# A two-layer graph network with LSTM mixing: one statistics instruction for two interleaved graphs, and the engines' orders written out as strings

**Trace summary.** The page is one execution under the profiler, slowest core; times in us unless marked ns, Lnnn a source line. Parts: engine busy times, 40 slices in busy tenths (PEclk is TensorE's granted clock), DMA queues, the critical chain, the costliest instruction groups (busy, mean ns, idle before and its releaser), DMA issues.

```text
span 797.6 us, 15543 instructions
## 1 busy us (share of the span) xinstructions
PE 776.8 (97%) x4964; PEld 533.7 (67%) x4964; DVE 712.5 (89%) x1817; ACT 600.9 (75%) x1195; POOL 105.5 (13%) x115
## 2 busy tenths in 40 slices
PE   8999999999999999999999999999999989999995
PEld 6666777777767777777777677767776556444542
DVE  4787989999999999999999999999999998788996
ACT  4777777777777777777786878687868765698698
POOL 0000000000000000000000000000000100188595
PEclk9999999999999999999999999999999999999998
DMA  5110001010101010101010101010000000145245
GB/s 202 31 50 1 1 28 54 28 53 28 53 28 54 26 53 26 53 26 53 26 53 26 53 26 53 27 53 26 30 27 28 27 27 28 53 159 165 100 184 211
DMA packets 17694, 44.45 MB, mean 56 GB/s; under 512 B 2032, under 2 KB 3184, under 8 KB 17520
## 3 DMA queue, kind: packets, MB, share of 16 engines
q1 hardware_dynamic: 17504, 43.81, 15.3%
q10 hardware_dynamic: 144, 0.07, 0.0%
HBM read 27.09 MB, written 16.78 MB: 55 GB/s over the span
## 4 chain that ended last, share of the span: by engine, by line
PE 82%; DVE 9%; ACT 5%; issue 2%; DMA 1%; POOL 0%; ACTq 0%; DVEq 0%; POOLq 0%
PE gate_bank L967 15%; PE gate_bank L968 15%; PE gate_bank L982 6%; PE gate_bank L992 6%; PE gate_bank L1045 5%; PE front_bank L877 3%; PE back_bank L921 3%; ACT z L1205 3%; PE front_bank L894 3%; PE front_bank L882 3%; PE front_bank L888 3%; PE gate_bank L951 3%; PE gate_bank L952 3%; PE gate_bank L953 3%; PE gate_bank L975 3%
## 5 line engine op out<-in xcount | busy, mean ns | idle before, releaser
L967 PE MATMUL gate_bank<-h_hi,w_hi 128*128 128x256 f16 (+2 forms) x528 | 162.5, 308 | 4.4 <-DVE h_lo L1430 2.9
L968 PE MATMUL gate_bank<-h_hi,w_lo 128*128 128x256 f16 (+2 forms) x528 | 162.3, 307 | 0.0
L1138 ACT ACTIVATE gate_i<-gate_bank,lstm_bias 128x512 f32<-128x512 f32 (+2 forms) x176 | 99.5, 565 | 62.1 <-PE gate_bank L992 32.6
L1138 ACT ACTIVATE gate_o<-gate_bank,lstm_bias 128x512 f32<-128x512 f32 (+2 forms) x176 | 100.0, 568 | 31.2 <-PE gate_bank L992 20.8
L982 PE MATMUL gate_bank<-h_lo,w_hi 128*128 128x256 f16 (+2 forms) x384 | 116.2, 303 | 0.0
L967 PE MATMUL gate_bank<-s_hi,w_hi 128*128 128x256 f16 (+2 forms) x384 | 113.1, 302 | 0.5 <-DVE s_hi L1427 0.4
L968 PE MATMUL gate_bank<-s_hi,w_lo 128*128 128x256 f16 (+2 forms) x384 | 113.0, 302 | 0.0
L1413 DVE SCALAR_TENSOR_TENSOR gate_f<-gate_o,gate_f 128x512 f32<-128x512 f32 (+2 forms) x176 | 94.8, 538 | 19.7 <-ACT gate_f L1144 18.7
L1144 ACT ACTIVATE gate_f<-cell 128x512 f32<-128x512 f32 (+2 forms) x176 | 89.7, 510 | 28.1 <-DVE cell L1410 14.4
L766 POOL TENSOR_TENSOR rstd<-veps,neg_half 128x8 f32<-128x8 f32 x15 | 26.3, 1751 | 627.6 <-DVE veps L1353 627.6
L1138 ACT ACTIVATE gate_g<-gate_bank,lstm_bias 128x512 f32<-128x512 f32 (+2 forms) x176 | 99.5, 565 | 0.6
(11 more groups left out here) (265 smaller groups left out, 1723.2 us busy)
## 6 DMA issues: line engine op xcount, KB each, us to landing
x_kept<-normed_sb SPq DMA_DIRECT2D x16, 512.0 KB, 2.6
z<-x_kept SPq DMA_DIRECT2D x16, 512.0 KB, 3.7
rows_sb<-in_x SPq DMA_DIRECT2D x15, 512.0 KB, 3.3
x_front<-in_x SPq DMA_DIRECT2D x15, 512.0 KB, 4.2
out<-z SPq DMA_DIRECT2D x15, 512.0 KB, 3.1
z<-in_wr SPq DMA_DIRECT2D x1, 1536.0 KB, 6.6
x_front<-in_x SPq DMA_DIRECT2D x2, 256.0 KB, 3.3
out<-z SPq DMA_DIRECT2D x2, 256.0 KB, 2.6
```

Of the source, the lines that this page charges most:

```text
L967: mm(dst, w[0], v[0], start=start, stop=False)
L968: mm(dst, w[1], v[0], start=False, stop=False)
L1138: ins = activation(acts[gate][h][:, 0:n], gate_bank[h][bank_of(job, gate)][:, 0:n], ACT.Tanh if gate == "g" else ACT.Sigmoid, bias=lstm_bi ...
```

**Starting point.**

- time, median of 3 runs: 800.22 us (799.28 to 800.36)
- profiled execution, span: 797.6 us
- PE busy: 776.8 us (97%), 4964 matmuls
- DVE busy: 712.5 us (89%), 1817 instructions
- ACT busy: 600.9 us (75%), 1195 instructions
- POOL busy: 105.5 us (13%), 115 instructions
- chain that ended last, by engine: PE 82%, DVE 9%, ACT 5%, issue 2%, DMA 1%

**Reference program.**

```python
h = relu(einsum('ts,bsh->bth', adj, x @ Wg0 + bg0))
h = relu(einsum('ts,bsh->bth', adj, h @ Wg1 + bg1))
for p in range(1, 5):                     # windows of p nodes, 10 LSTM steps in all
    nw = T // p
    last = lstm_last(Wih[p-1], Whh[p-1], bih[p-1], bhh[p-1], h[:, :nw*p].reshape(B*nw, p, H))
    h = h.at[:, arange(nw)*p + (p-1)].set(last.reshape(B, nw, H))
x = layernorm(x + h)                      # mean and variance over 128 features, eps 1e-5
agg = einsum('nm,bmd->bnd', A_hat, x)
y = batchnorm(relu(batchnorm(agg @ W1.T + b1)) @ W2.T + b2)
x = layernorm(x + y)
```

**Patch.** Three things are changed. (1) `row_stats` calls the statistics instruction once for two graphs: the input is read as feature by feature with the two graphs alternating, so that its "even" half is one graph and its "odd" half the other, each already complete. (2) The instructions that combined even and odd features go: in the stages one small instruction (`row_veps`) stands for six, in the last layer norm two for five, and in both the steps in between that signalled and waited. (3) The planner and its table of preferences go; the order of each engine is now a string per turn, with a letter for each operation's stream (f front, e even and o odd LSTM, b back), and was planned anew.

```diff
@@ the planner's list of the back stage
-        ops.append(("DVE", ("back", "stats", n), 0.81, [("back", "residual", n)]))
-    for n in range(3):
-        ops.append(("DVE", ("back", "moments", n), (0.25, 0.15, 0.08)[n],
-                    [("back", "moments", n - 1) if n else ("back", "stats", 1)]))
-    ops.append(("POOL", ("back", "rstd"), 1.62, [("back", "moments", 2)]))
+        ops.append(("DVE", ("back", "stats", n), 2 * vector_us(2 * P), [("back", "residual", n)]))
+    ops.append(("DVE", ("back", "moments"), 0.08, [("back", "stats", 1)]))
+    ops.append(("POOL", ("back", "rstd"), 1.62, [("back", "moments")]))
@@ the orders
-def plan_order(halves):
...
+LOOP_CHUNKS = (3, 7)
+ORDER = {
+    "PE": (
+        "f",
+        "f",
+        "ffffffffffffffffffffffffeeeeffffffffeeeffffffffffffffeeeeeffffooeeeeeeffeeofffoffffooeeefeeefffff"
...
@@ row statistics
             def row_stats(t, bn_t, n):
-                for b in range(4):
-                    last = ve.bn_stats(bn_t[:, 4 * n + b, :], t[:, b * P:(b + 1) * P])
+                for b in range(0, 4, 2):
+                    pair = t[:, b * P:(b + 2) * P].rearrange("p (b d) -> p d b", b=2)
+                    last = ve.bn_stats(bn_t[:, 4 * n + b:4 * n + b + 2, :].rearrange("p b s -> p (b s)"), pair)
                 return last
-            def row_moments(bn_t, comb_t, veps_t, step):
...
+            def row_veps(bn_t, veps_t):
+                return ve.tensor_scalar(veps_t, bn_t[:, :, 2], 1.0 / P, EPS, ALU.mult, ALU.add)
@@ the last half's layer norm
+            def row_minus_mean(u, at):
+                ve.tensor_scalar(minus_mean[u][:, at], bn[u][:, at, 1], -1.0, None, ALU.mult)
-            def last_steps(n):
+            def last_veps(n):
                 at = slice(4 * n, 4 * n + 4)
-                for step in range(3):
-                    dve.wait_ge(last_moments, 4 * n + step + 1)
-                    row_steps(bn[0][:, at, :], comb[0][:, :, at], veps[0][:, at], step).then_inc(last_moments, 1)
+                dve.wait_ge(last_moments, 2 * n + 1)
+                if n == 0:
+                    row_minus_mean(0, at)
+                row_veps(bn[0][:, at, :], veps[0][:, at]).then_inc(last_moments, 1)
@@ the last layer norm (row_terms)
-                for step in range(3):
-                    dve.wait_ge(y_mom[u], 4 * (t + first_twice + seen) + step + 1)
-                    row_steps(bn[u][:, at, :], comb[u][:, :, at], veps[u][:, at], step).then_inc(y_mom[u], 1)
-                    if step == 1 and scaled_next:
-                        scale_z2(dve, scaled_set, *scaled_next)
+                dve.wait_ge(y_mom[u], 2 * (t + first_twice + seen) + 1)
+                row_minus_mean(u, at)
+                row_veps(bn[u][:, at, :], veps[u][:, at]).then_inc(y_mom[u], 1)
+                if scaled_next:
+                    scale_z2(dve, scaled_set, *scaled_next)
```

More of the change, by code:

```diff
@@ L197, in count_signals @@
     return total, at
[L201 to L210, removed]
-}
@@ L215 @@
[L215 to L324, removed]
-    ('DVE', 'back', ('back', 'stats', 1)): -0.4,
-    ('DVE', 'back', ('back', 'moments', 0)): -0.3,
-    ('DVE', 'back', ('back', 'moments', 2)): -0.25,
-    ('DVE', 'back', ('back', 'normed', 1)): -0.3,
-    ('ACT', 'back', ('back', 'mixed', 0)): -1.7,
-    ('DVE', 'back', ('back', 'mixed_low', 0)): 1.85,
-    ('PE', 'back', ('back', 'mix', 1, 0)): -0.95,
-    ('PE', 'back', ('back', 'z', 0)): -1.25,
-    ('PE', 'back', ('back', 'z', 1)): -0.2,
-    ('ACT', 'back', ('back', 'z_stored', 1)): -0.75,
-    ('PE', 'back', ('back', 'z', 2)): -0.6,
-    ('ACT', 'back', ('back', 'z_stored', 2)): -0.7,
-    ('DVE', 'back', ('back', 'z_stats', 2)): 0.6,
-    ('PE', 'back', ('back', 'z', 3)): -0.8,
-    ('ACT', 'back', ('back', 'z_stored', 3)): -0.6,
-}
@@ L343, in ahead @@
-def ahead(engine, stream, op, from_last):
-    kind = op[0][0:2] if isinstance(op[0], tuple) else op[0:2]
-    return (AHEAD_OP.get((engine, stream, op), 0) + AHEAD.get((engine, stream), 0) + AHEAD_KIND.get((engine, *kind), 0)
-            + AHEAD_LAST.get((stream, from_last), 0))
-def plan_order(halves):
-    streams = {"front": (lambda q: front_stage(q < FRONT_PAIRED), range(halves)),
-               "even": (lambda q: lstm_stage(), range(0, halves, 2)),
-               "odd": (lambda q: lstm_stage(), range(1, halves, 2)),
-               "back": (lambda q: back_stage(q >= halves - BACK_WIDE), range(halves - 1))}
-    rank = {"front": 0, "back": 1, "even": 2, "odd": 2}
-    engines = ("PE", "ACT", "DVE", "POOL")
-    queue = {(s, e): [(q, *o[1:]) for q in qs for o in stage(q) if o[0] == e]
-             for s, (stage, qs) in streams.items() for e in engines}
-    at = dict.fromkeys(queue, 0)
-    done, free, order = {}, dict.fromkeys(engines, 0.0), {e: [] for e in engines}
-    while True:
-        best = None
-        for e in engines:
-            for s in streams:
-                if at[s, e] >= len(queue[s, e]):
-                    continue
-                q, op, us, after = queue[s, e][at[s, e]]
-                needs = [(q, x) for x in after]
-                needs += [(q - by, x) for by, x in EARLIER.get(op, ()) if q >= by]
-                if (q, op) == (0, ("back", "tokens", 0, 0)):
-                    needs.append((FRONT_PAIRED - 1, ("mix1", "low", 1)))
-                if any(x not in done for x in needs):
-                    continue
-                start = max([free[e]] + [done[x][0] + SIGNAL_US[done[x][1]][e] for x in needs])
-                key = (round(start - ahead(e, s, op, halves - 1 - q), 4), rank[s], q)
-                if best is None or key < best[0]:
-                    best = (key, e, s, q, op, start, us)
-        if best is None:
-            return order
-        _, e, s, q, op, start, us = best
-        free[e] = start + us
-        done[q, op] = free[e], e
-        at[s, e] += 1
-        order[e].append((start, q, op))
@@ L393, in cut_order @@
-def cut_order(halves):
-    order = plan_order(halves)
-    cuts = [t for t, q, op in order["PE"] if op == ("mix0", "product", 0, 0) and q % 2 == 0]
-    chunks = {e: [[(q - 2 * k, op) for t, q, op in ops
-                   if (k == 0 or t >= cuts[k]) and (k + 1 == len(cuts) or t < cuts[k + 1])]
-                  for k in range(len(cuts))] for e, ops in order.items()}
-    runs = [(k0, k1) for k0 in range(1, len(cuts)) for k1 in range(k0 + 1, len(cuts))
-            if all(c[k] == c[k0] for c in chunks.values() for k in range(k0, k1))
-            and all(q + 2 * k0 >= by for c in chunks.values() for q, op in c[k0] for by, _ in EARLIER.get(op, ()))]
-    return chunks, max(runs, key=lambda r: r[1] - r[0])
+LOOP_CHUNKS = (3, 7)
@@ new lines @@
+ORDER = {
+    "PE": (
+        "f",
+        "f",
+        "ffffffffffffffffffffffffeeeffffffffeeeffffffffffffffeeeeeffffooeeeeeeffeeofffoffffooeeefeeefffff"
+        "feeeeffeeefofffffffoeeeeeeeeoffeeoooffoeeeooeooeeeeeffeeffeeooeeeeeefeeeeoooeeoeeeeoeeoeeoooooee"
+        "bbeebbefeooffffoooffffoooooffoffoeeeffffeebbbfbeooofffbbbboooooooobooeeeeefobofooooooboofeefoooo"
+        "ooooboofeeoooebbofoobbeeffffeeeeeeffeeffoeffffoeeeeeeeooeeoffffobbbbeeeffffooooeeffebobbbeeeeeoe"
+        "ebofeeeefbeeeefeebooeeeeeeeebeeooeeebboeeb",
+        "befoooooffffoooffffeeoffffoooooooffffooeeffffeooobbbbfoeoobbbbffofooooebooeeeeboooooooobooeefooo"
+        "ooobooooeeeoooobboofbbeeffffeeeeeefffefeooeffffeeeeeeeffffeeoofoffofeeebbebboooefoobbebbeeeeeoee"
+        "bfofeeeefbeeeefeeboeeeoeeeeebeeooeeebobeeb",
+        "befoooooffffoooffffeoeoffffooooooffffooeefeefoofobfbbbooofooooobbbbooeeebeeooooooeooooebfoffoooo"
+        "oobooofeebeooobbooofbbeeffffeeeeeffeffeeoooffffeeeeeeeeffffeeooffffoeeebbbbeooooeeobbbeboeeeeffb"
+        "eeofeeefeeebeeeeoofbeeeeeeeebeeooeeebbeebboooooefooooffffoooeeeffffooooofffoofbbbebeeooofffoobbb"
+        "bfooooooeoobeeoooeooooobeooeeboooooooobooeeooeobboebbooeeeeeeeeeeeeooobbbbeeooeeeoooooobbbbeeoob"
+        "eeeeeooeoooeoeeeeooooobooeeoooooooobooeeeeeeeebeeoooeeeeeeoeeeeooooooooobbbobooooooooooooooooobb"
+        "bbbbbboobbbb",
+    ),
+    "ACT": (
+        "f",
+        "fffffeeefefeeeefffeeeeoofeeeeefooooffeeeefooeeeeeffooeeeooeeeefeeoooeeeeefooeeeeoeoooeeeeeoooeee"
+        "eeefeofoeooofoeeofeboooofbeooboooeebeooooobeefoooobeooeoeeooooffoo",
+        "eeeeeofoeeeoeeofbeeefoeoobeeeeeboofbeeeeeoboeeebeeooeeeeeeefeofooooeef",
+        "ooofooefooeboobfoooboeoebeooooboeeoboooeeeoooeoofooofoeeeeeofoeeefeeooeefebeooobeeeeeboofbeeeeeb"
+        "ooeeebeeooeeeeeefeefoooooefe",
+        "ooofooeoooofbeoobooeoeebooooobeefoobooeeoboeooeoooffooeeeeeofooeeefeefoeeeebooobeeebeeoofebeeeeb"
+        "ooeeebeeooeeeeeeofeeooofoeeeooooofeboooobfooooobeeooobeooebeoooboeeoooeeooooooeeeeeooooeeebooobe"
+        "eooeebeeooooeeeooobooeeooobooeeeeeoobooeeeeeooooooooooooobboobbbb",
+    ),
+    "DVE": (
+        "f",
+        "f",
+        "ffffeeeeeffefeeffeeeefeeeoeeefooooefeeeoofofeeeeefefoeeeooeeeoeeeeooeeeoeeeoooeeeeeoeoooeeeeeeoo"
```

(119 more changed lines are left out.)

**Effect.** The kernel now needs 0.84% more time.

The changed kernel takes 807.29 us (median of 6 runs, 803.81 to 808.37) against 800.29 us for the kernel before: a ratio of 1.0084, 95% interval 1.0064 to 1.0104. It is slower by 7 us where 4 us less was forecast.

What follows compares the result with a forecast made beforehand. TensorE was taken to bound the recurrent layers. Gains of 1.5 us in the stages, 1.0 us at the last half's seam and 1.4 us at the final normalization summed to 3.9 us, so 796.3 us, likely 791.5 to 799.5 us.

Steps and rivals of the forecast that it cites:

- the strongest danger: In 16 halves, the new order makes TensorE wait 0.4 us more each: 6.4 us lost, about 804 us; slower 0.08.
- TensorE bounds the loop, and less work on VectorE gains little there: Recurrent layers: TensorE busy 81.89 of 82.00 us a turn; VectorE's 0.9 us less per half buys looser waits only.
- 1.5 us from the stages, the new order's gain among it: Over 16 halves, looser waits gain 0.1 us each, 1.5 us in all, including the new order's fill and drain gain.
- 1.0 us at the last half's seam: Last half's statistics to powers: 1.0 us saved a bank, GpSimd's 1.01 us then binding between the two, 1.0 us gained.
- 1.4 us at the last layer norm: Final normalization: 1.4 us gained from its start and few early waits; ScalarE, 19.85 of 20.00 us busy, soon limits.
- A stride of 128 elements might slow the statistics: VectorE's statistics instructions: reading input with a stride of 128 elements could slow them; no size or separate chance given.

Runs made afterwards that it cites:

- small loads: The changed kernel with the two 512 KB input loads of each half inside the loop fetching 64 of 1,024 columns only: 797.03 us, ratio 0.9966.

**Why the prediction was wrong.**

**The main cause of the measured outcome: the place of VectorE's loop in its program, which, by the packets, had it fetch code again at every jump back.** The change left 22 instructions fewer in its loop and 68 fewer ahead of it, so that the loop, by the count of the packets, came to lie across four blocks of about 128 instructions instead of three. VectorE then stood still for 4.2 to 4.9 us at each of three jumps, TensorE for about 4 us, and TensorE ran at 0.50 of its full clock for 6.8 us afterwards: a turn of 88.4 us instead of 81.75 us. With VectorE's program moved by 64 empty instructions and nothing else changed, the kernel took 788.1 us instead of 807.3 us; moved by 128 it took 805.9 us; the kernel before, moved by 64, went from 799.7 to 808.0 us. The step of the prediction that failed is its account of the loop, in which TensorE bounds the turn, less work on VectorE buys looser waits only, and the strongest danger is an order that makes TensorE wait for a result. Its sum had no term for fetching code. TensorE did wait for a result of VectorE, but for a reason that lay in neither the order nor the work: the place of the instructions. It cost 19.2 us, against the 3.9 us that all terms of the sum were to gain. The forecast gave a slower kernel a chance of 0.08 and a rival time of about 804 us; that this lies near the measured 807 us is luck, as the wait that it priced is not the one that came.

That it is a fetch of code is the author's reading, and three measurements agree with it: 4.2 to 4.9 us of idle time at the jump that no wait explains; 5 packets of 8,192 bytes on the instruction queue in a turn (302.73 to 391.23 us), where the turns without the idle time have none (302.73 to 385.11 us before, 297.69 to 379.44 us with the shift of 64); and a result that goes with the place of the code, 807.3 us as it was, 788.1 us moved by 64 instructions, 805.9 us moved by 128. That the loop of the changed kernel lies in four blocks is a count from its packets, which start when VectorE has started 23, 153 and 284 of its 306 instructions. A shift by 64 leaves it in three, by the same count, and then none moves. The kernel before lies in three by this count, and its four-block version, moved by 64, has its 5 packets a turn too. That three blocks stay on the engine and four do not, and why, is not shown; every kernel that ran agrees with it. A block of 128 instructions is likewise the author's estimate, from the 128 to 133 instructions between packets and from the loss, which a shift of 64 took away and one of 128 brought back.

**TensorE bounds the loop, and less work on VectorE gains little there:** right as long as no code is fetched. In the old order with the new statistics a turn took 82.38 us, as before, though VectorE was busy for 1.1 us less in it. That is 0.6 us in each half of the batch, where 0.9 us was forecast; the 0.6 us are busy time alone, without the dropped hand-overs.

**1.5 us from the stages, the new order's gain among it:** mis-sized. With the fetch out of the way, the last half's statistics began at 668.46 us instead of 676.54 us, 8.1 us earlier. The kernel with both halves of the change is 9.5 us faster than the one with the statistics alone (788.1 against 797.6 us). So the new order is the larger half of the change, and the prediction had put it, with the fill and the drain (the start and the end of the stages, outside the loop), inside these 1.5 us. Of the 8.1 us, 4.2 us came ahead of the three turns with a jump, 2.1 us in them and 1.8 us behind them. In the loop a turn fell from 82.4 to 81.75 us with TensorE recorded busy for all of it, so a busy share of 99.9% before was no bound on what an order can gain. In the fill TensorE was visibly not full: in the kernel before it was busy for 76.07 of the first 80 us.

**1.0 us at the last half's seam:** right. From the first statistics to the second power 3.28 us became 2.35 us. GpSimd's own work, the first power and a small product of 0.20 us, then binds between the two powers, which start 1.24 us apart. In the old order with the new statistics the same stretch took 2.36 us, but began 0.7 us later than before, so that little of the gain was left at its end.

**1.4 us at the last layer norm:** right within its size. From the second power to the end of the span it was 117.8 us before and 116.65 us after, 1.1 us less. In a stretch of 20 us there, ScalarE went from 19.85 to 20.00 us busy, and VectorE from 18.86 to 15.42 us.

**A stride of 128 elements might slow the statistics:** it did not. An instruction on 256 interleaved columns took 418 ns. By the 279 ns of one on 128 columns and 1.08 ns for each further column it would be 417 ns.

Put together: 0.9 us and 1.1 us at the two seams and 8.1 us in the stages make the profiled span 10.2 us shorter (797.6 to 787.4 us, with the 64 empty instructions). Without them it is 806.5 us, 19.1 us longer: the three turns with a refetch cost 20.5 us, and the part ahead of them is 1.5 us shorter.

**What to carry to other kernels.**

In this kernel a loop's cost went with the place of its code: a turn took 88.4 or 81.75 us with the same work in it. When an edit changes the number of instructions in a hardware loop or ahead of it, compare one turn and the instruction queue's packets before judging the edit by its total. The mark was idle time put down to "issue" on the first operation after the jump (4.2 to 4.9 us here), and 64 empty instructions ahead of the loop, where VectorE idled for 4.65 us anyway, were both the test and the cure. The number has to be tried: here 64 cured one kernel and harmed the other, and 128 changed next to nothing. If the idle time can't be avoided, try the large loads away from the jump: with small ones there it was 2.3 us instead of 4.2 us.

**What the runs showed of the hardware.**

The instruction queue q14 moved packets of 8,192 bytes (35 of them, 0.29 MB, in the changed kernel), and a steady turn of a loop of 306 or 328 VectorE instructions had either none of them (81.75 and 82.4 us a turn) or 5 (88.5, 85.4 and 84.7 us), the last three of which started 128 to 133 VectorE instructions apart. The turns with packets had idle time of VectorE at the jump: 2.5 us with no load under way, 2.3 us with small loads, and 4.2 to 4.9 us behind two loads of 512 KB in the changed kernel (3.6 to 4.5 us with it moved by 128); the first code packet started 1.0 us after the jump in the first two cases and 2.9 to 3.6 us after it in the changed kernel. TensorE kept its full clock (1.00) after it had stood still for 1.8 to 2.0 us in the kernel before, moved by 64. With the small loads and 2.0 us it kept it once and fell to 0.50 for 3.4 us twice. After 3.9 to 4.6 us in the changed kernel it was at 0.50 for 6.8 us each time, so 4 us of idle time became 6.7 us of a turn. A statistics instruction on 256 columns with a stride of 128 elements took 418 ns, where 279 ns for 128 contiguous columns and 1.08 ns for each further one make 417 ns.
